# A 16-image attention and four-direction scan kernel: the issue order of its steps and row loads is changed

### What does this kernel compute?

```python
# block 1: self-attention with pooled keys and values
theta = x @ w_theta; phi = maxpool2x2(x @ w_phi); g = maxpool2x2(x @ w_g)
x = x + sigma * (softmax(theta @ phi.T) @ g @ w_o + b_o)

# block 2: a selective scan (I = 128 channels, N = 16 states) over 256 pixels,
# in four orders: plain, columns reversed, rows reversed, both
hs, gate = split(rmsnorm(x) @ W_in.T)
hs = silu(causal_conv4(hs) + conv_b)
dt_r, B, C = split(hs @ W_x.T);  dt = softplus(dt_r @ W_dt.T + b_dt);  A = -exp(A_log)
state[t] = exp(dt[t] * A) * state[t-1] + dt[t] * B[t] * hs[t]      # for each i, n
y = (sum_n state[t] * C[t] + hs * Dp) * silu(gate)
h = rmsnorm(x + y @ W_out.T)
out = layernorm(mean of h over the four orders)
```

### What does the change do?

No instruction is added or removed, and no wait or buffer is altered. On all engines and on the queue of SyncE, which issues the DMAs, the order of the calls in `steps` and in `finish` is another. `prologue` is as it was. The core of the diff:

```diff
 # SyncE, steps
+                load_c(b, 2)
                 load_b(b, 7)
-                load_c(b, 2)
                 load_c(b, 3)
+                load_c(b, 4)
+                load_c(b, 5)
                 load_b(b, 8)
                 load_b(b, 9)
-                load_c(b, 4)
+                if later:
+                    load_x(later)
                 load_b(b, 11)
-                load_c(b, 5)
                 load_c(b, 6)
                 load_c(b, 7)
+                load_c(b, 8)
                 load_b(b, 12)
-                load_c(b, 8)
-                if later:
-                    load_x(later)
+                load_b(b, 14)
                 load_c(b, 9)
-                load_b(b, 14)
                 load_c(b, 10)
                 load_c(b, 11)
-                if coming:
-                    store_bc(coming)
                 load_b(b, 15)
                 load_c(b, 12)
                 if coming:
-                    load_b(coming, 1)
+                    store_bc(coming)
                 load_c(b, 13)
-                if coming:
-                    load_b(coming, 2)
                 load_c(b, 14)
                 load_c(b, 15)
                 if coming:
+                    load_b(coming, 1)
+                    load_b(coming, 2)
                     load_b(coming, 3)
                     load_c(coming, 0)
+                    load_c(coming, 1)
...
 # TensorE, finish
                 sum_state(j, 7)
-                skip(j, 0)
-                turn_input(j, 11)
+                turn_input(j, 13)
                 sum_state(j, 8)
+                out_final(done)
                 sum_state(j, 9)
-                out_final(done)
-                turn_input(j, 13)
                 sum_state(j, 10)
-                hid_residual(j)
+                sum_state(j, 11)
                 turn_input(j, 15)
-                skip(j, 1)
-                sum_state(j, 11)
                 sum_state(j, 12)
                 sum_state(j, 13)
                 sum_state(j, 14)
                 sum_state(j, 15)
+                hid_residual(j)
                 hid_proj(j)
...
 # ScalarE, steps
+                ps_decay(b, 3)
                 sb_decay(b, 4)
                 if done:
                     hid_squares(done)
-                ps_decay(b, 3)
-                sb_decay(b, 10)
...
                 ps_decay(b, 8)
+                sb_decay(b, 10)
                 ps_decay(b, 9)
...
-                sb_decay(b, 13)
+                ps_decay(b, 11)
                 if coming:
                     bt_copy(coming)
-                ps_decay(b, 11)
+                act_input(b, 13)
+                ps_decay(b, 12)
                 if later:
                     theta_copy(later)
-                ps_decay(b, 12)
                 if coming:
                     dut_copy(coming, 0)
-                act_input(b, 13)
-                if coming:
+                sb_decay(b, 13)
+                if coming:
+                    sb_decay(coming, 0)
                     dut_copy(coming, 1)
+                ps_decay(b, 14)
+                if coming:
                     act_input(coming, 0)
-                ps_decay(b, 14)
...
 # GpSimd, steps
                 product(b, 3)
+                product(b, 4)
                 scan_input(b, 8)
-                product(b, 4)
                 scan_input(b, 9)
                 scan_input(b, 11)
+                product(b, 7)
                 scan_input(b, 12)
-                product(b, 7)
-                scan_input(b, 14)
                 if coming:
                     scan_weight(coming)
                 product(b, 9)
                 product(b, 10)
+                scan_input(b, 14)
                 scan_input(b, 15)
...
 # VectorE, finish
                 scan(j, 14)
+                product(j, 14)
                 scan(j, 15)
-                product(j, 14)
...
 # VectorE, steps
                 scan(b, 1)
+                product(b, 1)
                 if done:
                     gated(done)
-                product(b, 1)
...
                 scan(b, 3)
+                if done:
+                    hid_norm(done)
                 scan(b, 4)
                 scan(b, 5)
-                if done:
-                    hid_norm(done)
                 product(b, 5)
                 scan(b, 6)
+                product(b, 6)
                 scan(b, 7)
-                product(b, 6)
                 product(b, 7)
                 scan(b, 8)
...
                 scan(b, 14)
+                if later:
+                    row_max(later)
+                product(b, 14)
+                scan(b, 15)
                 if done:
                     out_norm(done)
-                product(b, 14)
-                scan(b, 15)
                 product(b, 15)
```

More of the change, by code:

```diff
@@ L368, in finish @@
                 load_c(j, 2)
+                load_b(j, 7)
                 load_c(j, 3)
-                load_b(j, 7)
                 load_b(j, 8)
+                load_b(j, 9)
                 load_c(j, 4)
+                load_b(j, 12)
                 load_c(j, 5)
-                load_b(j, 9)
                 load_c(j, 6)
-                load_b(j, 12)
                 load_c(j, 7)
@@ L379, in finish @@
                 load_c(j, 9)
+                load_b(j, 14)
                 load_c(j, 10)
-                load_b(j, 14)
                 load_c(j, 11)
@@ L385, in finish @@
                 load_c(j, 14)
+                store_out(done)
                 load_c(j, 15)
-                store_out(done)
                 store_out(j)
             def steps(b, done, coming, later):
+                load_c(b, 2)
                 load_b(b, 7)
-                load_c(b, 2)
                 load_c(b, 3)
+                load_c(b, 4)
+                load_c(b, 5)
                 load_b(b, 8)
                 load_b(b, 9)
-                load_c(b, 4)
+                if later:
+                    load_x(later)
                 load_b(b, 11)
-                load_c(b, 5)
                 load_c(b, 6)
                 load_c(b, 7)
+                load_c(b, 8)
                 load_b(b, 12)
-                load_c(b, 8)
-                if later:
-                    load_x(later)
+                load_b(b, 14)
                 load_c(b, 9)
-                load_b(b, 14)
                 load_c(b, 10)
                 load_c(b, 11)
-                if coming:
-                    store_bc(coming)
                 load_b(b, 15)
@@ L426, in steps @@
                     store_out(done)
-                if coming:
-                    load_c(coming, 1)
             program(sp, prologue, steps, finish)
@@ L649, in finish @@
                 done = j + -1
+                hid_residual(done)
                 sum_state(done, 13)
-                hid_residual(done)
                 sum_state(done, 14)
                 sum_state(done, 15)
+                turn_input(j, 4)
                 sum_state(j, 0)
                 hid_proj(done)
+                hid_mean(done)
                 sum_state(j, 1)
-                turn_input(j, 4)
                 sum_state(j, 2)
-                hid_mean(done)
+                out_mean(done)
+                skip(j, 0)
                 sum_state(j, 3)
-                out_mean(done)
                 sum_state(j, 4)
+                sum_state(j, 5)
                 out_square(done)
-                sum_state(j, 5)
+                skip(j, 1)
                 turn_input(j, 10)
+                turn_input(j, 11)
                 sum_state(j, 6)
                 sum_state(j, 7)
-                skip(j, 0)
-                turn_input(j, 11)
+                turn_input(j, 13)
                 sum_state(j, 8)
+                out_final(done)
                 sum_state(j, 9)
-                out_final(done)
-                turn_input(j, 13)
                 sum_state(j, 10)
-                hid_residual(j)
+                sum_state(j, 11)
                 turn_input(j, 15)
-                skip(j, 1)
-                sum_state(j, 11)
                 sum_state(j, 12)
@@ L703, in steps @@
                 sum_state(b, 0)
-                sum_state(b, 1)
                 if done:
@@ L707, in steps @@
                 turn_input(b, 4)
+                sum_state(b, 1)
                 if coming:
                     conv(coming, 0)
-                sum_state(b, 2)
-                sum_state(b, 3)
                 if done:
@@ L715, in steps @@
                     gate_proj(coming)
+                sum_state(b, 2)
+                if coming:
                     conv(coming, 1)
-                sum_state(b, 4)
+                sum_state(b, 3)
                 if coming:
@@ L720, in steps @@
                     step_proj(coming, 0)
-                skip(b, 0)
+                sum_state(b, 4)
                 sum_state(b, 5)
                 sum_state(b, 6)
+                turn_input(b, 10)
                 if coming:
                     bc_proj(coming)
-                turn_input(b, 10)
+                skip(b, 0)
```

(80 more changed lines are left out.)

### Where does the old version spend its time?

How to read it: one execution, slowest core, us unless ns; L and a number is a source line. 1 busy time by engine, 2 the same in 40 slices (tenths; PEclk the granted TensorE clock), 3 DMA queues, 4 the chain that set the end, 5 groups by cost and what they waited for, 6 DMA issues and landing times. The chain is left out here.

```text
span 844.8 us, 10601 instructions
## 1 busy us (share of the span) xinstructions
PE 790.7 (94%) x2774; PEld 407.6 (48%) x2774; DVE 773.9 (92%) x529; ACT 767.0 (91%) x1452; POOL 768.0 (91%) x354
## 2 busy tenths in 40 slices
PE   8689999999999999999999999999999999999797
PEld 6335444454545545454544545445454544545353
DVE  2499999998999999999999999999999998999982
ACT  4999999999999999999999999999999999998761
POOL 0589999899999999989998999989999899999992
PEclk9799999999999999999999999999999999999999
DMA  1788979799897979989798887979889897998770
GB/s 46 272 282 287 327 242 362 241 320 321 299 311 255 354 260 315 315 295 316 261 325 296 305 296 265 344 257 336 301 303 307 280 326 244 340 315 296 283 240 4
DMA packets 73419, 239.58 MB, mean 284 GB/s; under 512 B 12816, under 2 KB 16144, under 8 KB 73360
## 3 DMA queue, kind: packets, MB, share of 16 engines
q1 hardware_dynamic: 73360, 238.91, 82.6%
HBM read 235.73 MB, written 3.15 MB: 283 GB/s over the span
## 5 line engine op out<-in xcount | busy, mean ns | idle before, releaser
L1085 POOL TENSOR_TENSOR inp<-du,b_all 128x1024 f32<-128x1024 f32 x190 | 444.5, 2361 | 45.4 <-DMA b_all<-bc_dram 39.6
L608 PE MATMUL ps_y<-state,packed 128*128 128x512 f32 x1024 | 466.1, 595 | 5.9 <-POOL state L1093 5.9
L1251 DVE TENSOR_TENSOR_SCAN ps_x<-ps_x,inp 128x1024 f32<-128x1024 f32 x132 | 300.9, 2285 | 15.3 <-ACT ps_x L858 13.5
L1093 POOL TENSOR_TENSOR state<-state,c_all 128x1024 f32<-128x1024 f32 x124 | 291.0, 2358 | 13.2 <-DVE state L1251 9.9
L608 PEld LDWEIGHTS ps_y<-state,packed 128*128 128x128 f32 x1024 | 189.5, 190 | 214.5 <-issue 199.9
L858 ACT ACTIVATE ps_x<-step,a_neg 128x1024 f32<-128x1024 f32 x190 | 210.0, 1109 | 20.0 <-DVE state L1260 12.3
L1260 DVE TENSOR_TENSOR state<-ps_x,c_all 128x1024 f32<-128x1024 f32 x132 | 159.6, 1214 | 12.6 <-issue 9.1
L888 ACT ACTIVATE scaled<-dut,bt 128x128 f32<-128x128 f32 x528 | 160.9, 389 | 0.5
L1244 DVE TENSOR_TENSOR_SCAN state<-decay,ps_x 128x1024 f32<-128x1024 f32 x66 | 149.3, 2263 | 7.4 <-PE ps_x L593 7.4
L1251 DVE TENSOR_TENSOR_SCAN state<-ps_x,inp 128x1024 f32<-128x1024 f32 x58 | 131.8, 2274 | 1.8 <-issue 1.6
L593 PE MATMUL ps_x<-packed,scaled 128*128 128x128 f32 x528 | 71.2, 278 | 10.2 <-ACT scaled L888 9.3
(11 more groups left out here) (127 smaller groups left out, 637.7 us busy)
## 6 DMA issues: line engine op xcount, KB each, us to landing
c_all<-bc_dram SPq DMA_DIRECT2D x256, 512.0 KB, 6.2
b_all<-bc_dram SPq DMA_DIRECT2D x190, 512.0 KB, 6.4
bc_dram<-bc_rows SPq DMA_DIRECT2D x64, 32.0 KB, 1.6
xa<-in_x_t SPq DMA_DIRECT2D x16, 64.0 KB, 5.2
out<-ofin SPq DMA_DIRECT2D x16, 64.0 KB, 4.5
packed<-in_packed SPq DMA_DIRECT2D x1, 635.0 KB, 4.3
packed<-in_packed SPq DMA_DIRECT2D x1, 129.0 KB, 2.2
w_qkv<-in_w_qkv SPq DMA_DIRECT2D x1, 64.0 KB, 2.0
```

Source lines behind the costliest of these rows:

```text
L608: last = mm(ps_y[:, HALF * half:HALF * (half + 1)], ident, state[n % H_RING][:, HALF * half:HALF * (half + 1)], start=(n == 0), stop=(n == ...
L1085: tt(inp[i % IN_RING][:, :], du[b.buf][:, :], b_all[i % B_RING][:, :], ALU.mult).then_inc(pool_inputs, 1)
L1093: tt(state[n % H_RING][:, :], state[n % H_RING][:, :], c_all[n % C_RING][:, :], ALU.mult).then_inc(pool_products, 1)
L1251: v.tensor_tensor_scan(held if KINDS[b.num][n] == "P" else x, x, inp[i % IN_RING][:, :], 0.0, ALU.mult, ALU.add).then_inc(scans, 1)
```

### How long did it take before?

| What | Value |
|---|---|
| time, median of three | 846.77 us |
| time of the profiled execution | 846.64 us |
| its span | 844.8 us |
| busy over the span: TensorE, VectorE, ScalarE, GpSimd | 790.7, 773.9, 767.0, 768.0 us |
| busy from 450 to 500 us: TensorE, VectorE, ScalarE, GpSimd | 48.02, 48.70, 47.92, 46.66 us |
| busy from 500 to 550 us: the same | 48.22, 47.75, 47.96, 49.15 us |
| busy from 800 us to the end (844.8): the same | 37.72, 27.28, 19.12, 28.42 us |
| granted TensorE clock from 50 us to 800 us | 1.00 |
| DMA share from 450 to 500 us | 0.88 |

### What happened to the run time?

The edit saved 1.5% of the run time.

The kernel after takes 833.3 us (median of four runs, 831.22 to 834.13), beside 845.91 us for the kernel before in the same comparison. The ratio is 0.9849, with a 95% interval of 0.9818 to 0.9881. The profiled execution took 834.13 us with a span of 832.3 us.

The account below looks back on a forecast made before the run. The prediction held that no single engine bounds mid-run, all four being 93 to 98 per cent busy, so only idle time could be won. 846.8 - 6.8 (mid-run) - 1 (end) = 839 us, range 829 to 850 us.

Parts of the forecast that it names:

- scan 8 waits for the buffer that product 6 frees; moving product 6 gives ScalarE the length of a scan more: VectorE in mid-run: 0.24 and 1.59 us idle before scan 8; product 6 ahead of scan 7 frees the decay's buffer earlier.
- the wait before product 14 is a late row C: VectorE in mid-run: 0.79 us idle before product 14; row C's load now goes ahead of two next-image loads.
- GpSimd now does other work first instead of waiting for row B of n = 14: GpSimd in mid-run: it waited 2.21 us for this row and now does other work first; no separate gain given.
- ScalarE gives back part, 0.45 of the 1.31 us per image is kept: Mid-run: ScalarE, with 47.92 us of work in 50, limits the gain to 6.8 us over 15 images.
- the last image wins 1 us: At the end: residual moved into TensorE's gate wait, skips earlier; product 14 before scan 15 leaves only about 1 us.
- The way to the slower side, the gate later and TensorE waiting for it: TensorE's projection: gate after product 1 loses 0.6 us per image, 9 us in all, giving 856 us; slower side 0.21.

### Why was the prediction right in direction and wrong in its parts?

The forecast was 839 us, with 829 to 850 us as the range; 833.3 us was measured. The gain is idle time won back in mid-run, as forecast. But in the profiled executions it is 16.5 us over 13 images where 6.8 us over 15 was forecast, the step that named the move behind it does not hold, and the last image lost where it was to win. That the total lay in the range is in part luck: the wait that was to go did shrink, but not by the move that was credited with it.

**The main cause.** The row loads and GpSimd's work were put in an order that fits together. The old order left GpSimd idle before the input of n = 14 (1.62 us for scan 8 in one image, 2.21 us for row B in another), with the products that free the row buffers behind it. It also held the DMA queue at the store of the next image's rows for 38.7 us in 600, beside 22.5 us in the new kernel. GpSimd's waits for row B fell from 10.0 to 1.6 us in 600, and VectorE's products, which had waited 7.9 us for rows C, wait no more. With the new order of the queue and of GpSimd in the images 0 to 14 alone, the kernel took 838.7 us beside 845.2 us for the kernel before, and 49.21 us per image instead of 49.93: about half of the whole gain. Neither part does it by itself: the queue alone gave 857.5 us, GpSimd alone 851.1 us. The other half, down to 48.66 us per image and 833.3 us, comes with the new order of VectorE, ScalarE and TensorE, and only on top of the rows: without the new row and GpSimd order it made 881.4 us. Which moves of these three engines bring that half is not shown, as no run separates them.

**Step "scan 8 waits for the buffer that product 6 frees; moving product 6 gives ScalarE the length of a scan more": wrong.** With product 6 moved alone the kernel took 849.2 us. ScalarE was busy with table loads and the next image until 508.77 us, 2.16 us after product 6 had freed the buffer, and the wait of 1.59 us fell only to 1.21 us. In the kernel before, the freed buffer and ScalarE's own work ended within 0.14 us of each other, and the step took the buffer for the only limit. In the new kernel the wait is 0.49 us. It is also 0.49 us in most images with the new order of VectorE, ScalarE and TensorE and the old rows, so it is those three orders that shorten it; by which move is not shown. Moving product 6 and ScalarE's decay of n = 10 on top of the new rows, without TensorE's new order, gave 850.7 us: scan 8 waited less, and scan 10 waited for transposes that stood behind another waiting matmul.

**Step "the wait before product 14 is a late row C": right, but not for the reason given.** The row landed at 479.1 us and the product started at 479.19 us. Product 14 waited 3.8 us in 600, and products 5 and 1, which the prediction did not name, another 4.1 us; all of it is gone with the new order of queue and GpSimd. The step held that the load was late behind two other loads. But it was issued 0.08 us after GpSimd's product 10 had freed its buffer, so GpSimd's order held it. A queue that puts it ahead of the two others without GpSimd's new order makes rows B late instead, 28.3 us of waiting in 600 beside 10.0 us.

**Step "GpSimd now does other work first instead of waiting for row B of n = 14": right,** and more important than I took it to be: it had no term of its own in the sum, but without it the new queue order made the kernel slower.

**Term "ScalarE gives back part, 0.45 of the 1.31 us per image is kept": mis-sized.** 1.27 us per image was won, 16.5 us over 13 images. ScalarE's busy time had room: it went from 575.4 to 586.0 us in 600, and its waits fell from 15.5 to 5.4 us. An engine 96 per cent busy was not the limit, because its idle time was in good part waits for others, which the new order shortened too.

**Term "the last image wins 1 us": wrong in the total.** TensorE's row of sums at the end did get shorter, from 20 matmuls (8.60 us) to 16 (6.87 us):

```profile
812.33 6.87 PE ps_y L605 x16
```

and the gate followed the end of scan 15 after 4.6 instead of 5.7 us. But VectorE lost more ahead of it, above all here, where its norm of image 14 stands two scans and a product earlier than before and waits for ScalarE's inverse, while ScalarE itself had waited 5.21 us for TensorE's projection of that image:

```profile
783.22 0.69 DVE L1276 TENSOR_TENSOR hnorm<-ps_w,hinv 128x512 f32<-128x512 f32 x1 [3.59 <-ACT hinv L902]
```

From the gate of image 13 to the end it took 1.8 us more than before. With the old order of the last image put back, this part took 108.5 us instead of 109.4, beside 107.7 us in the kernel before, so about half of the loss seems to lie in the order. The whole took 830.7 us, not told apart from 833.3 us.

**The way to the slower side, the gate later and TensorE waiting for it: did not come.** TensorE's weight loads for the projection waited for the gate 12.0 us in 600 before and 9.1 us after. The row of twelve sums ahead of the gate now ends with it: in one image of mid-run it ended 0.04 us before the gate started, at 479.79 us, where before it had ended 0.96 us ahead, at 437.22 us. TensorE comes to the projection later too.

### What carries over to other kernels?

When all engines are some 95 per cent busy and each works through a fixed list, a wait names what ended last, and another limit can stand right behind it: look at what the releasing engine did just before, and whether it was free. Orders on different engines and on the DMA queue belong together: parts of the whole set of moves made this kernel slower in five runs, while the whole set made it faster. A load or store that waits in a DMA queue holds up every load behind it. So what frees the buffers (here GpSimd's products) has to move with the queue, and so has what makes the stores ready: with a late copy of the output and a row C behind its store, the queue stood still 31.1 us in 600 and VectorE waited 15.1 us for that row.

### What was not expected of the hardware?

The size of the losses. Changing the order of the queue alone cost 1.5%, and three engines without their rows cost 4.5%, though no work was added; the DMA share of mid-run was 0.85 and 0.81 there, beside 0.88 before. And the new order runs with a regular beat: from image 2 to image 13 the gates stand 48.37 and 48.97 us apart in turn, to within 0.01 us, while the old order's distances run from 49.2 to 50.7 us without a pattern. Why the old one wanders was not tried.
